# Attention without the products that nothing reads in its filling steps

### What is the reference?

```python
q = (x @ Wq.T).reshape(B, S, NH, DK).transpose(0, 2, 1, 3)
k = x @ Wk.T
v = x @ Wv.T
dist = jnp.einsum('bhqd,bkd->bhqk', q, k) * scale
dist = jax.nn.softmax(dist, axis=-1)
att = jnp.einsum('bhqk,bkd->bhqd', dist, v)
```

### What does the change do?

`keep_up` and its constant go, and so does the parameter by which the four steps asked for it. Nothing else is touched.

```diff
         def _(pe):
-            FILLING = 6
-
-            def keep_up(n):
-
-                for _ in range(n):
-                    pe.matmul(m.ps[4][:, :], m.causal_bf[:, :], bcast(m.ident_bf[:, :], 1, HU), start=True, stop=True,
-                              skip_group_check=True)
-
             def scores(t):
...
-            def logits(t, u, filling=False):
+            def logits(t, u):
                 if u == 0:
                     pe.wait_ge(*maxima_stacked(t))
                     pe.wait_ge(*s.blocked((t.b + 1) * HU))
                 pe.wait_ge(*s.exped(2 * t.b + u))
-                if filling:
-                    keep_up(FILLING)
...
                 if on[LAG_T]:
-                    logits(Item(i, q, LAG_T), 0, not on[LAG_X])
+                    logits(Item(i, q, LAG_T), 0)
```

### What did one profiled run look like?

The page is one execution under the profiler, slowest core; times in us unless marked ns, Lnnn a source line. Parts: engine busy times, 40 slices in busy tenths (PEclk is TensorE's granted clock), DMA queues, the critical chain, the costliest instruction groups (busy, mean ns, idle before and its releaser), DMA issues. The chain is left out here.

```text
span 3114.9 us, 71203 instructions
## 1 busy us (share of the span) xinstructions
PE 2533.4 (81%) x22052; PEld 1743.0 (56%) x22052; DVE 2163.5 (69%) x5405; ACT 1649.3 (53%) x3258; POOL 1784.8 (57%) x2125
## 2 busy tenths in 40 slices
PE   6879969999789998877999543897689779878973
PEld 4555636666546666534776532565456546555652
DVE  3764647777557776556776777786767767686867
ACT  4654567777337776213666621574257337535743
POOL 3744647666136664148886632585467537655854
PEclk9989989999999999989999676998899889999997
DMA  4221200000000000000000000120122012102200
GB/s 147 94 73 61 74 23 1 0 0 0 1 0 0 0 0 1 0 16 1 0 0 1 27 2 16 64 96 12 34 71 82 0 48 96 44 0 69 97 5 27
DMA packets 101694, 100.22 MB, mean 32 GB/s; under 512 B 10192, under 2 KB 98576, under 8 KB 100880
## 3 DMA queue, kind: packets, MB, share of 16 engines
q1 hardware_dynamic: 101520, 98.04, 9.6%
HBM read 17.06 MB, written 2.10 MB: 6 GB/s over the span
## 5 line engine op out<-in xcount | busy, mean ns | idle before, releaser
L632 DVE TENSOR_REDUCE small<-banks 128x8 f32<-128x1024 f32 x384 | 465.6, 1218 | 172.4 <-PE banks L511 170.6
L482 POOL CAST blocks<-stack 32x512 fp32r<-32x512 f32 x768 | 474.7, 618 | 89.8 <-PE banks L527 33.3
L589 ACT ACTIVATE ring<-banks 128x1024 f32<-128x1024 f32 x384 | 393.6, 1025 | 183.8 <-PE banks L527 176.8
L970 POOL TENSOR_TENSOR small<-small,C 128x4 f32<-128x4 f32 (+1 forms) x128 | 155.7, 1216 | 413.0 <-DVE small L933 410.4
L527 PE MATMUL banks<-blocks,stack 128*128 128x512 f32 x768 | 306.3, 477 | 23.0 <-ACT ring L589 11.6
L1146 ACT ACTIVATE arena<-banks,arena 128x128 f32<-128x128 f32 x512 | 192.2, 462 | 128.9 <-DVE arena L1223 128.9
L569 PE MATMUL banks<-ring 128*32 128x128 f32 x6144 | 210.4, 278 | 3.4 <-ACT ring L604 1.5
L462 POOL TENSOR_TENSOR arena<-arena,ring 128x256 f32<-128x256 f32 x192 | 140.2, 737 | 121.7 <-DVE ring L662 56.9
L1035 PE MATMUL banks<-W,arena 128*128 128x512 f32 x384 | 202.4, 611 | 2.6 <-ACT arena L1181 2.6
L569 PEld LDWEIGHTS banks<-ring 128*32 128x32 f32 x6144 | 158.7, 111 | 74.1 <-issue 42.2
L1023 POOL TENSOR_TENSOR arena<-arena,C 128x16 f32<-128x16 f32 x64 | 186.0, 2907 | 12.8 <-DVE arena L1249 12.4
(11 more groups left out here) (278 smaller groups left out, 6627.7 us busy)
## 6 DMA issues: line engine op xcount, KB each, us to landing
stack<-ring SPq DMA_DIRECT2D x384, 128.0 KB, 2.1
stack<-arena SPq DMA_DIRECT2D x192, 128.0 KB, 2.1
W<-experts SPq DMA_DIRECT2D x4, 1220.0 KB, 5.6
W<-weights SPq DMA_DIRECT2D x1, 4422.0 KB, 15.9
ring<-ctx_t SPq DMA_DIRECT2D x16, 256.0 KB, 2.8
blocks<-small SPq DMA_DIRECT2D x192, 16.0 KB
X<-x SPq DMA_DIRECT2D x4, 512.0 KB, 6.4
out<-X SPq DMA_DIRECT2D x8, 256.0 KB, 2.3
```

The source lines that it names most:

```text
L482: pool.tensor_copy(m.QB[rows, t.par, :, j, :], m.Qd[rows, t.slot, :, t.half].bitcast(F32)).then_inc(s.blocked.sem, 1)
L589: act.activation(m.PTS[:, (2 * t.at + u) % 3], m.banks[:, 4:6, :], ACT.Exp, scale=scale).then_inc(s.exped.sem, 1)
L632: dve.tensor_reduce(m.mxs[:, t.par, 2 * u:2 * u + 2, :], m.banks[:, 2 * u:2 * u + 2, :].rearrange("p j (r s) -> p j r s", r=NU), AXX, ALU. ...
L970: pool.tensor_tensor(m.rv[:, p, 0:n], m.ve[:, p, 0:n], m.c("minus_half")[:, 0:n], ALU.pow).then_inc(s.rstd.sem, 1)
```

### What were the times without the change?

| | |
|---|---|
| time, median of 3 runs | 3120.34 us (3117.84 to 3130.46) |
| the profiled execution's own time | 3116.69 us |
| its span | 3114.9 us |
| mean granted TensorE clock | 0.921 |
| TensorE matmul busy | 2533.4 us (81%) |
| VectorE busy | 2163.5 us (69%) |
| GpSimd busy | 1784.8 us (57%) |
| ScalarE busy | 1649.3 us (53%) |

### What did the forecast say?

It took TensorE as the busiest engine in the steady steps (9.63 of 10 us), so an earlier start comes through; 33 - 12 - 3 = 18 us, 3120 - 18 = 3102 us, 8 times in 10 between 3084 and 3126.

### What happened to the run time?

Change in run time: -1.1%.

The kernel took 3091.3 us (median of 4 runs, 3085.8 to 3099.1), the kernel before 3125.4 us on the same chip. The ratio is 0.9893 with a 95% interval of 0.9857 to 0.9930: 34 us faster, between 22 and 45. Timed a second time beside other runs it took 3087.7 us against 3120.3 us, ratio 0.9897 [0.9878, 0.9916].

A forecast was written before the change was run, and what follows sets the result against it.

The forecast's parts named there:

- one step in four at the lower clock: Filling steps: six products take 2.20 us in one slow step, 1.11 us in three others; 5.5 us a call, 33 us in all.
- The lower clock: Filling of each call: without products TensorE regains full speed later, half a step's work at half speed; 2 us a call, 12 us.
- the strongest rival: Filling: clock stays low mostly, about 16 us a call, some 7 us of work doubled against 5.5 us saved; about 3132 us.
- The waits for DMA in the first call: First call: TensorE later waits for a DMA, so an earlier start is partly waited away; takes back 3 us.
- the wait of 2.26 us: First call: TensorE's later wait for a DMA at one place, the basis for the 3 us taken back.
- 33 - 12 - 3: All six calls: products' time saved, less the lower clock, less the first call's DMA wait; 18 us faster.

The follow-up runs named there:

- run 10: Not a run: words from "the filling does run 10 to 14 us at it", the time most calls' fillings spend at the lower clock.

### Why was the prediction right in its direction and too small in its size?

The forecast was 3102 us, 18 us faster, in a range of 3084 to 3126; measured were 3091.3 us, 34 us faster, with a 95% interval of 22 to 45. Below, the filling of a call is the stretch from its first scores to the logits of its sixth sequence; of the kernel after there are two traces, the second with the span nearer to the median.

**The main cause** of the gain is the time that the products took on TensorE, ahead of work that all else waited for: 37.6 us in 24 steps, read from the first product's start to the start of the logits behind it. With twelve products in place of six, 33.7 us more of them, the kernel took 34 us more, between 27 and 38. The forecast put them at 33 us, from one step in four at the lower clock; in the trace ten of the 24 ran all or partly at it. This step was right, and 4.6 us short.

**The lower clock was to take back 12 us, 2 us a call.** The traces bear out this step, and its size roughly. Without the products the clock is low for 79 us of the six fillings in place of 48, and of these 48 some 21 fell on the products themselves. With twelve idle products a call put into two of TensorE's waits, where the trace shows them delaying nothing, it was low for 14 us and the fillings were 12.7 us shorter than in the second trace after, 2.1 us a call; three other traces without products in the filling put the difference at 5 to 18 us. This also answers the strongest rival, the filling at the lower clock throughout: in most calls the filling does run 10 to 14 us at it, and that costs 1 to 3 us a call and not the 7 it was priced at. TensorE spends part of that time waiting for the maxima (2.29 us) and the exponential (1.11 us), as it does at either clock, and at the full clock it waits longer for loads (12.3 us in place of 4.5 over the fillings). The Trainium skill, "TensorE: Matmul & The Clock Gate", Part 1, says that the throttled clock is the default and activity releases it; this trace agrees, with a granted clock of 0.57 in the first call's filling without products and 1.00 with them in the waits. Its section "Terms" puts the penalty of throttled time at that time times one minus the granted share; for the 78.6 - 13.6 = 65 us that would be an estimate of 32 us. Here it was 12.7 us in that pair of traces and 17.5 us in the widest, and the measurement decides.

**The waits for DMA in the first call were to take back 3 us. Here the prediction failed.** The term had the wrong sign for the call as a whole. In the fillings it is there: the waits of TensorE for loads in all six rose from 2.1 us to 4.5 us in the second trace of after and 9.5 us in the first, as here in the first call (L503 are the scores):

```profile
69.81 0.67 PE L503 MATMUL banks<-stack 32*128 32x128 f32 x16 [2.11 <-DMA stack<-arena]
```

The fillings gained 22.0 us in the second trace, 2.9 us less than 37.6 - 12.7, and 2.4 us of that are these waits. But behind the filling the first call took 119.4 us before and 110.0 and 111.6 us in two traces after, on the same work. With the products left out in the first call alone the kernel gained 14.5 us, between 9 and 19, although the products took 6.6 us there. From its first scores to its last mix that call took 164.4 and 161.8 us in two traces with its six products, and 150.4, 152.9 and 153.9 us in three without. The forecast took the wait of 2.26 us as one that stays, which an earlier TensorE would run into. It was a late load: its last transfer landed 4.1 us behind its issue, where the median is 2.1 (79 to 84 us, before):

```profile
stack<-arena SPq DMA_DIRECT2D x1, 128.0 KB, 4.1
```

Without the products the waits for loads in that stretch fell from 9.1 to 4.6 us, and the clock, which had fallen in it, stayed up (0.94 to 1.00). So in place of 33 - 12 - 3 the sum reads 37.6 - 12.7 - 2.9 + 7.8 = 29.8 us; the six calls of the second trace are 28.9 us shorter, and the times differ by 32 to 34 us. Without the 7.8 us the sum would be 22 us, near the 18 of the forecast.

**Why fewer loads were late** is shown less firmly. The loop in the first call is tight: operands are loaded for two sequences at a time, a pair; a pair's load has to wait for the logits of an earlier pair, and from those logits to the scores that need the load it takes about 9 us once it has settled; it took 10 to 12 us before the change from the fifth to the tenth pair, where loads were late (the last packet over 2.05 us behind the last issue, in place of 1.7 to 1.9). Over nine traces the stretch behind the filling took 110.0 to 110.5 us with no late load, 111.6 to 111.8 with one, 112.9 with two and 114.6 to 119.4 with four or five. A load was late in 66 of 67 cases in which a fetch of code began 0.5 to 1.0 us ahead of its regular end. The products made TensorE's code longer by 48 instructions a call as well as taking time, and both move the fetches against the loads. With the products left out and the code moved by 72 instructions, four loads were late and the call took 157.1 us; moved by 256 instructions, the size of one fetch, one was late and it took 151.6 us, as after (152.9, 153.9). That is one trace each, two traces of the same first call differ by 1 to 3 us, and the moved code alone does not bring back all that the products cost there (164.4). No run took out the time and kept the instructions, so how much of the 8 us is the place of the code and how much the moved moments stays open.

**The rest** differs from run to run: in the two traces of after the five other calls took 845.2 and 835.9 us, with late loads at other places.

### What carries over to other kernels?

Idle products that keep TensorE's clock up cost their full time where they stand behind the last wait ahead of real work (34 us for 33.7 us here). Put in front of a wait that is there anyway they kept the clock up (1.00 in place of 0.57 in a filling) and delayed nothing that the trace shows; that version took 3080.4 us, against 3087.7 and 3091.3 without any, with intervals that still touch. A wait for DMA in a profile isn't always the speed of the loads: compare the landing of several loads of the same size before pricing it, and see what else ran in the queues when one was late. In unrolled code, a change in the number of instructions also moves the fetches of code, so one call among several that gains more than its share is to be looked at by itself.

### What did the runs show of the hardware?

Loads land late where a fetch of code falls into their end. In nine traces of this kernel's versions there are 756 loads of a pair of sequences (six transfers of 128 KB; the first two pairs of each call left out). Of 412 with no fetch of 8 or 16 KB between half a microsecond ahead of their first issue and their regular end (1.8 us behind their last issue), 4 landed late (their last packet over 2.05 us behind the last issue); of 344 with one, 132. Where the last such fetch began 0.5 to 1.0 us ahead of the regular end, 66 of 67 landed late, at 3.0 us in the mean in place of 1.7 to 1.8; more than 2 us ahead of it, 8 of 171. The Trainium skill, "Runtime: NRT & Kernel Launch", section "Instruction fetch mechanics", says that code comes in blocks of 16 KiB or 256 instructions through a DMA queue, and that crossing a block is mostly hidden. The 256 records in the mean between fetches agree; from the loads it was not hidden here.

Waits that are already met are not free: 72 such instructions put off TensorE's first scores by 7.8 us and 256 by 29.4 us, some 0.11 us each.
